# Two of four q/k stores moved to the scalar engine's queue, and the expert phase's first rows waited for inside it

## The edit

`phase_qkv` stores two batches instead of three. The stores of batches 2 and 3 are issued by ScalarE at the head of the attention phase. At the end of attention VectorE computes the slots of batch 3's first half (`locate`) before it takes the output of the unit before. GpSimd waits there for the sends of earlier batches and not for its last eight; `phase_experts1` waits for those in SyncE's queue, between the weights and the rows of block 0, and in GpSimd's queue ahead of its next sends. There GpSimd sends the rows of the last half before the results of block 0. Two buffers that these sends read (`parcel` and the index) are kept beyond the attention phase.

```diff
--- before.py
+++ after.py
@@ -980,7 +980,7 @@
             def _(sp):
                 for dst, src in loads:
                     sp.dma_start(dst, src).then_inc(s_w, 16)
-                for b in range(B - 1):
+                for b in range(B - 2):
                     sp.wait_ge(s_split, 2 * (b + 1) * BG)
                     store_batch(sp, part, dram, s_store, b)
                     if b == 0:
@@ -1320,7 +1320,7 @@
     return nc.tensor.matmul(dst[:, 0:(n + 1) * E], k.all_one[:], earlier, start=False, stop=True, skip_group_check=True)
 
 
-def phase_attention(k, V, C, part, dram, bufs, s_store, s_begin, s_slot, packed, rows, s_pads, before, route_w, signals, taken, plan):
+def phase_attention(k, V, C, part, dram, bufs, s_store, s_begin, s_slot, packed, rows, s_pads, before, route_w, signals, taken, plan, parcel, half_index):
 
 
 
@@ -1344,7 +1344,6 @@
         halfmax, top, rest = tmp("halfmax", [P, 2, TOPS, 2]), tmp("top", [P, 2, GT * 4]), tmp("rest", [P, GT * 4])
         mparts = tmp("mparts", [P, 2, GT, 12], BF16)
         mrows = tmp("mrows", [12, 2, GN], BF16)
-        parcel = tmp("parcel", [P, 6 * F1])
         raw = parcel[:, 0:2 * F1].rearrange("p (i f) -> p i f", i=2)
         halves = parcel[:, 2 * F1:].bitcast(F32R).rearrange("p (i n f) -> p i n f", i=2, n=2)
         s_raw, s_halves, s_packed, s_high = k.sems("pk", "raw halves packed high")
@@ -1357,6 +1356,7 @@
         space = part[:].rearrange("p a b c s -> p (a b c s)").bitcast(F32)
         wide = [space[:, 2 * TB * RW + i * S:2 * TB * RW + (i + 1) * S] for i in range(4)]
         whole, first = Routing(k, ph, "early", TB, space, wide), Routing(k, ph, "half", GT, parcel[:], wide)
+        first.index = half_index
         z = Plan(k, ph, "plan1", taken, plan)
 
         def routing(j):
@@ -1403,7 +1403,6 @@
                                      k.ins["L1_ffn_W2"][e].rearrange("(c f) d -> f c d", f=P)).then_inc(s_raw, 16)
 
                 fill_slot(sp, bufs, dram, s_slot[1], 0, 1)
-                store_batch(sp, part, dram, s_store, B - 1)
                 max_rows(0)
                 for slot in range(PART_SLOTS):
                     sp.wait_ge(s_store[slot], STORES * len(range(slot, B, PART_SLOTS)))
@@ -1520,8 +1519,8 @@
                     if b >= 0 and at == 6:
                         send(b, 8, 16)
                 weigh(B - 1)
+                pool.wait_ge(s_sent, POOL_SENDS[B - 1])
                 send(B - 1, 0, 2 * GT)
-                pool.wait_ge(s_sent, POOL_SENDS[B])
 
             @block.tensor
             def _(pe):
@@ -1709,6 +1708,8 @@
                     act.wait_ge(s_chosen, count(DVE_CHOICES, j, "shift"))
                     nc.scalar.activation(r.scr["p"][:], r.scr["p"][:], ACT.Exp).then_inc(s_taken, 1)
 
+                for b in (B - 2, B - 1):
+                    store_batch(act, part, dram, s_store, b)
                 k.load_table(ACT.Exp)
                 rows_out(0, p_max)
                 for u in range(HALVES):
@@ -1805,14 +1806,15 @@
                         locate(b)
                     if u == LAST + 6:
                         shift(B - 1)
+                    if u == LAST + 7:
+                        locate(B - 1)
                     if u:
                         normalise(u - 1)
+                    if u == LAST + 7:
+                        dve_have(k, chain_r, z, first.rank[0:1, GT, :], True)
+                        dve_plan(k, chain_r, z, 0, EARLY)
                     if u == LAST + 6:
                         choose(B - 1)
-                    if u == LAST + 7:
-                        locate(B - 1)
-                        dve_have(k, chain_r, z, first.rank[0:1, GT, :], True)
-                        dve_plan(k, chain_r, z, 0, EARLY)
                     for n in range(TOPS // 2):
                         if u + 2 < HALVES:
                             tops(u + 2, n)
@@ -1907,9 +1909,12 @@
                     wait_pos(sp, s_yT, n - WT_RING + 1)
                     sp.dma_start(w[:, n % WT_RING, 0:WUSED].bitcast(F32), packed[ds(e, 1), :, 0:WUSED].rearrange("o p w -> p (o w)")).then_inc(s_w[n % WT_RING], 16)
 
+                weights(0)
+                sp.wait_ge(s_rest, POOL_SENDS[B])
                 for n in range(EARLY):
                     token_rows(n)
-                    weights(n)
+                    if n + 1 < EARLY:
+                        weights(n + 1)
                 for n in range(EARLY, NB):
                     if n == EARLY:
                         sp.wait_ge(s_chosen, count(DVE_CHOICES, B, "plan"))
@@ -2043,13 +2048,13 @@
                 pool_rows(k, r, tile0).then_inc(s_norm, 1)
                 pool.wait_ge(s_piece, count(PE_PIECES, B, "features"))
                 pool_features(k, pool, chain, r, b)
-                results_of(0)
                 pool.wait_ge(s_chosen, count(DVE_CHOICES, B, "pick"))
                 pool_weights(k, pool, chain, r, tile0)
                 pool.wait_ge(s_chosen, count(DVE_CHOICES, B, "index"))
+                pool.wait_ge(s_rest, POOL_SENDS[B])
                 for i in range(2 * GT):
                     pool_send(k, r, rows, i, s_rest)
-                for n in range(1, NB):
+                for n in range(NB):
                     results_of(n)
 
             @block.vector
@@ -2129,6 +2134,7 @@
         before = k.sb("before", [P, 2, E], BF16)
         plan, taken = k.sb("plan", [1, 2, NB], mybir.dt.int32), k.sb("taken", [1, E])
         signals = k.sems("route", "piece taken chosen scaled sent")
+        parcel, half_index = k.sb("parcel", [P, 6 * F1]), k.sb("half_index_kept", [P, 2, GT], U32)
         route_w = (k.w_out, k.w_route, k.b_gated)
 
         def tensor(stack, name, shape, dt=F32):
@@ -2161,7 +2167,7 @@
 
             C = k.HT[:].rearrange("p (t d) -> p t d", d=D)
             phase_attention(k, V, C, part, (q_dram, k_dram), bufs, s_store, s_begin, s_slot, packed, rows, s_pads, before, route_w,
-                            signals, taken, plan)
+                            signals, taken, plan, parcel, half_index)
         phase_experts1(k, C, rows, packed, results, plan, taken, before, route_w, signals)
```

## What the kernel has to compute

```python
h = _layernorm(x) * (1 + ca) + sa
q, k, v = (_split_heads(h @ w.T + bias, 16) for w, bias in projections)   # q also / sqrt(8)
attn = softmax(einsum("bhqd,bhkd->bhqk", q, k))
x = x + ga * (einsum("bhqk,bhkd->bhqd", attn, v) merged @ out_w.T + out_b)
h = _layernorm(x) * (1 + cb) + sb
P = softmax(h @ Wg); mask = one_hot(top_k(P, 2)).sum(-2); P_norm = P * mask / sum(P * mask)
y_e = gelu(h @ W1[e] + b1[e]) @ W2[e] + b2[e]          # for each of 8 experts
x = x + gb * sum_e y_e * P_norm[..., e]
```

## Where the time went without the edit

| what | us |
|---|---|
| time before, median of 3 (lowest, highest) | 1362.54 (1361.81, 1367.5) |
| profiled execution: its own time, and its span | 1362.16, 1360.4 |
| VectorE's maxima (L1736), first and last start | 399.5, 1106.1 |
| routing ranks of batch 3's first half copied by ScalarE (L1705), end | 1123.66 |
| first product of block 0 in the expert phase (L753), start | 1158.37 |
| second plan copied by VectorE (L1295), start | 1205.26 |
| TensorE turns the rows of block 7 (L1971), start | 1213.31 |
| busy over the span: PE, DVE, ACT, POOL | 82%, 78%, 65%, 35% |

### Its profile

One profiled execution on the slowest core, in us unless ns is written; L12 is line 12 of the kernel. 1 busy time (PEld: TensorE's weight loads), 2 busy tenths in 40 slices (PEclk: granted clock), 3 DMA queues, 4 the chain that ended last, 5 costly groups with the idle time before them and its releaser, 6 DMA issues. The chain is left out here.

```text
span 1360.4 us, 23482 instructions
## 1 busy us (share of the span) xinstructions
PE 1113.4 (82%) x8582; PEld 549.6 (40%) x8582; DVE 1062.8 (78%) x1703; ACT 889.8 (65%) x1621; POOL 470.8 (35%) x627
## 2 busy tenths in 40 slices
PE   3475589999646999999989999989999896869990
PEld 3343267777421333332322333323323232658880
DVE  4587767777578999998799988989898972767763
ACT  3342344444532988987778987868878784858870
POOL 2212235555610133132305204024022083376663
PEclk9699799999765999999899999989989997979995
DMA  3994000000273223321001100102000012668755
GB/s 149 409 408 173 34 0 1 0 0 0 71 266 113 67 68 118 118 76 51 2 26 61 50 4 25 48 18 72 25 2 2 2 60 81 229 239 280 267 171 186
DMA packets 51100, 135.12 MB, mean 99 GB/s; under 512 B 9946, under 2 KB 16242, under 8 KB 46896
## 3 DMA queue, kind: packets, MB, share of 16 engines
q1 hardware_dynamic: 34912, 81.11, 17.4%
q10 hardware_dynamic: 10064, 39.85, 7.3%
q0 software_dynamic: 6016, 12.74, 2.6%
HBM read 62.87 MB, written 72.25 MB: 99 GB/s over the span
## 5 line engine op out<-in xcount | busy, mean ns | idle before, releaser
L1736 DVE TENSOR_REDUCE halfmax<-p_m 128x2 f32<-128x1024 f32 x512 | 600.6, 1218 | 52.8 <-PE p_m L1568 47.6
L1721 ACT ACTIVATE prob<-p_s 128x512 f32<-128x512 f32 x1024 | 551.9, 595 | 115.5 <-PE p_s L1584 94.5
L1595 PE MATMUL p_out<-prob,Vs 128*32 128x256 f32 x4096 | 336.6, 401 | 24.1 <-ACT xn L1684 16.1
L1568 PE MATMUL p_m<-K,Q 48*128 48x512 bf16 x1024 | 210.0, 407 | 47.4 <-DVE halfmax L1736 31.2
L1584 PE MATMUL p_s<-Q,K 51*128 51x512 bf16 x1024 | 214.2, 390 | 1.4 <-DMA Q<-mrows 1.1
L1595 PEld LDWEIGHTS p_out<-prob,Vs 128*32 128x32 f32 x4096 | 82.3, 109 | 204.4 <-issue 121.3
L1568 PEld LDWEIGHTS p_m<-K,Q 48*128 48x128 bf16 x1024 | 49.8, 93 | 252.0 <-issue 141.9
L873 POOL TENSOR_TENSOR mid_parts<-hT,mid_parts 128x512 fp32r<-128x512 f32 x64 | 83.9, 1311 | 91.5 <-ACT mid_parts L798 91.4
L2035 POOL DMA_INDIRECT results<-scaled,index x92 | 96.1, 1044 | 54.3 <-DVE scaled L2075 30.6
L1584 PEld LDWEIGHTS p_s<-Q,K 51*128 51x128 bf16 x1024 | 84.3, 95 | 41.9 <-ACT prob L1721 20.9
L1444 POOL TENSOR_TENSOR mparts<-top,ones 128x16 bf16<-128x16 f32 x32 | 7.7, 241 | 256.4 <-DVE top L1742 234.1
(11 more groups left out here) (418 smaller groups left out, 1805.5 us busy)
## 6 DMA issues: line engine op xcount, KB each, us to landing
slot_rows<-fill ACTq DMA_DIRECT2D x1, 33800.0 KB, 89.0
w_ring<-packed_weights SPq DMA_DIRECT2D x23, 1026.5 KB, 5.6
got<-slot_rows SPq DMA_DIRECT2D x23, 520.0 KB, 6.0
packed_weights<-parcel SPq DMA_DIRECT2D x8, 1024.0 KB, 5.0
Q<-q_parts SPq DMA_DIRECT2D x64, 96.0 KB
K<-k_parts SPq DMA_DIRECT2D x64, 96.0 KB
parcel<-in_L_ffn_W SPq DMA_DIRECT2D x16, 256.0 KB, 5.4
q_parts<-part SPq DMA_DIRECT2D x4, 768.0 KB, 4.9
```

What stands on the lines that cost most here:

```text
L1568: last = nc.tensor.matmul(pair_of(("top", u, n))[:, par * GN:(par + 1) * GN], Q[rows_of, q, pair, at:at + P], K[rows_of, q, pair, kh * GN: ...
L1595: last = nc.tensor.matmul(p_out[32 * h:32 * h + 32, part * HQ:(part + 1) * HQ], Vs[:, quad(u) % 2, kt, h, :], prob[:, kt % 2, h, part * HQ ...
L1721: nc.scalar.activation(prob[:, kt % 2, h, :], score_tile(4 * kt + h)[:, :], ACT.Exp).then_inc(s_exp, 1)
L1736: nc.vector.tensor_reduce(halfmax[:, u % 2, n, :], pair_of(("top", u, n))[:, :].rearrange("p (a s) -> p a s", a=2), AX_X, ALU.max).then_in ...
```

## On the chip

Change in run time: -0.91%.

The changed kernel takes 1351.83 us (median of 4 runs, 1348.13 to 1355.58), the kernel before 1364.65 us beside it (4 runs, 1361.81 to 1367.5). The ratio is 0.9909, with a 95% interval from 0.9883 to 0.9935: about 12.4 us less (8.9 to 16.0), where 12.5 were forecast. The profiled execution took 1355.58 us, its span is 1353.8 us.

What follows compares the result with a forecast made beforehand. Two borders where every engine waits for the last were taken to cost time, with VectorE's maxima pacing the stretch after the first. Sum: 1362.5 - 6.5 (first border) - 6 (second) = 1350 us, range 1345.5 to 1356.

Steps and rivals of the forecast that it cites:

- The first border: Before the attention: with batch 2's stores gone from SyncE, it opens at about 392.2 instead of 398.8, 6.5 us sooner.
- the tail: Second border through block 0's rows and their split: forecast to give 6 us of the total gain.
- the twelve stores: Head of the attention: ScalarE issues them in about 15.7 us, until 408, before its first real work at 413.3.
- The second border: Between attention and experts: it opens at about 1140.6 instead of 1148.9, as GpSimd's last sends need not land first.
- The early computation of the slots: End of attention: VectorE computes GpSimd's index 4.7 us sooner, so the sends end at 1137.6.
- The rows of block 0: Start of the experts: turned at 1154.5 before, they come some 5 us sooner.
- their split: Block 0's rows: their split no longer queues behind the residual and its statistics, giving about 1 us more.
- a landing near 4 us after the output (1144.2): Last sends of the attention: they end at 1137.6 and land near 1144.2, before SyncE loads block 0's rows.
- the 5.0 of the forecast: SyncE's request for block 0's rows: it needs about 1 us after the landing near 1144.2; compute ends at 1140.2.
- The wait before block 7: Expert phase: it stays, hanging on the second plan and not on the sends that GpSimd now issues first.
- the second plan: Expert phase, on VectorE: made at the same point of its order as before, it keeps the wait before block 7.

## Afterwards

### Why the prediction was right, and which of its steps missed

The kernel became about 12.4 us faster (ratio 0.9909, interval 0.9883 to 0.9935, that is 8.9 to 16.0 us), and 12.5 us were forecast. The main cause is that two borders between blocks, at which every engine waits for the last one, open sooner. At the first, the opening moved from 7.0 to 0.35 us after VectorE's last split; at the second, the first product of the experts moved from 18.1 to 12.65 us after the attention's last output. Each part of the change alone makes the kernel faster: the first border's alone 7.0 us (4.2 to 9.7), the tail's alone 9.8 us by its ratio (6.0 to 13.7), where its trace accounts for 5.5 us up to block 0 and 0.5 up to block 7. That the total came within 0.1 us of the forecast is luck in part, as two of the steps below were wrong in mechanism.

Point by point:

- The first border would open 6.5 us sooner, since SyncE's issue of batch 2's stores was what it waited for. Right: 6.7 us, and the attention behind it kept its 741 us.
- ScalarE would issue the twelve stores in 15.7 us and still have time. Right in the outcome: they took 14.5 us (from 398.0 to 412.5), and 5.0 us were left. Not foreseen was that SyncE's eight loads, issued at the same time, took 10.3 us in place of 7.2. ScalarE's queue is not what matters: with the stores issued by SyncE behind those loads, the kernel took 1349.5 us, and the first maxima's rows started 21.0 us after the border opened, as in the changed kernel.
- The second border would open at once, at about 1140.6, 0.4 us after the attention's last output. This is the step that failed. It opened 2.2 us after that output, and it was not the output that it waited for. The prediction had put the whole 6.6 us between GpSimd's last send and the old opening down to the landing of that send. The traces' semaphore records have it landed 1.5 to 1.6 us after its issue in all eight profiled kernels. What follows is GpSimd's DRAIN at the end of the block. In the five kernels in which GpSimd no longer waits for the landing, the drain ended 4.65 us after the issue of the last send and the border opened at 4.89; in the three that wait, the drain started behind the landing, took 4.64 us, and the border opened at 6.61 to 6.64. So dropping that wait won only 1.7 us at the border.
- The early computation of the slots would let the sends, and with them the rows of block 0, come 4.7 us sooner. Right, and it is nearly the whole gain of the tail: alone in the kernel before, it brought block 0 forward by 4.75 us (ratio 0.9971, interval 0.995 to 0.9992). With it alone undone in the changed kernel, block 0 came 4.8 us later, which leaves 0.7 us of the tail's 5.5.
- The rows of block 0 would be turned 5 us sooner, and their split, freed from the queue behind the residual, would give 1 us more: 6 in all. It was 4.3 and 1.2, so 5.5. Step by step: the last send ended 4.7 us sooner; from there to the request for the rows it took 7.1 us instead of 7.6; but from the request to their turning it took 5.6 us instead of 4.65. The prediction had the rows wait for a landing near 4 us after the output (1144.2). They did not: the last send had landed 5.6 us before the request. The request came 1.2 us behind that for block 0's weights, the same distance as between the two requests before, when nothing was waited for between them. So putting the weights first gave back 1.2 of the 1.7 us won at the opening. All the same the request stood 4.4 us after the output, 0.6 sooner than the 5.0 of the forecast. The further 1.0 us, from the request to the turning, was not in the forecast either, and the two errors nearly cancel. It came in every kernel that loads block 0's 1 MB of weights ahead of the rows (5.6 to 5.7 us in four, 5.2 in one, against 4.64 and 4.65 in the three with the rows first). Rows first, with the rest of the change kept, was not tried. The 1.2 us of the split are the other side of this delay. VectorE's residual starts 5.9 us after the opening in both kernels; the rows were turned 5.7 us after it before, and so were split behind the residual and its statistics, and are turned 7.8 us after it now, when these are done. So rows first would win at most 2.2 us and lose the split's 1.2 again, some 1 us in all, an estimate from these rows.
- The wait before block 7 would stay, as it hangs on the second plan. Right: TensorE waited 8.6 us there (before 9.7). The stretch up to it became 1.0 us shorter, which was not forecast. With the results of block 0 sent first again it grew by 1.8 us, and there a VectorE instruction with a median of 0.68 us once took 3.44 us beside GpSimd's work on the payload; before the change it took 3.45 us. With the new order that work runs earlier and the longest took 1.13 us. Over all eight profiled kernels the stretch took 54.9 to 55.7 us with the old order and 53.9 to 54.4 with the new one; that this one instruction is the whole reason is likely, but not shown.

The sum: 6.7 us at the first border, 0.3 within the attention, 5.5 from the last output to block 0, 1.0 from there to block 7, less 1.0 in the stretch to the end, is 12.5 us. Against the forecast the first border gave 0.2 more and block 0 0.5 less, and the three small terms, none of them forecast, add up to 0.3. That the last stretch grew in this pair of traces is not explained; it ranged from 145.1 to 148.1 us over the profiled executions.

### What to carry to other kernels

At a border where all engines wait, find the engine whose queue opens last, and count the issue of its transfers as work: stores that nobody needs yet belong behind the border, in any queue that has the time. When GpSimd's sends end last, find the step that starts them sooner: here that brought 4.75 us, while all else that was changed around them brought 0.7. Before a wait for a landing is blamed for a late border, look up when the landing came: here it was there after 1.5 of 6.6 us, and the rest was GpSimd's drain, which stays when the wait goes. And count what is put ahead of a request in its queue: the weights ahead of the rows cost more than half of what the earlier opening gave.

### What the runs showed of the hardware that was not expected

A border did not open when GpSimd had issued its last indirect send, although nothing in the program waited for its landing: it opened 4.89 us after that issue in five kernels out of five. The traces' own records show a DRAIN of GpSimd at the end of the block, which ended 4.65 us after the issue and so 3.2 us after the landing. Where the kernel waits for the landing first, the drain still took 4.64 us behind it. What it does in that time, no record shows. At the first border, with no sends in the block, GpSimd's drain was over before the last split, and the opening came 0.35 us after VectorE.

SyncE's loads of K took a median of 1.39 us each to issue beside ScalarE's stores, and 0.69 us where SyncE was alone (the kernel with all stores in SyncE's queue). ScalarE's twelve stores were not slower for it: they took 14.5 us, and 14.4 in SyncE's queue alone. A second queue is not needed for slow loads: in the kernel before, SyncE's second and third loads, right behind its own stores, took 1.36 and 1.19 us. Whether the queue or the stores' traffic slows them is open. Side by side the twenty issues took 14.5 us, in one queue 20.4. The Trainium skill says that DMAs started by different engines run on the same 16 DMA engines, and that starting them from several engines saves only the time of starting them (DMA: Bandwidth & Descriptors, section "Issuing engines are not separate DMA queues"). The trace agrees: 5.9 us of issue were saved, and the first maxima's rows came no sooner for it.

A VectorE subtraction with both inputs in SBUF took 3.44 and 3.45 us beside four GpSimd operations that read SBUF too, where its median is 0.68. The Trainium skill says that such a pair contends for a shared pair of ports, held for a whole instruction (SBUF — State Buffer, section "SBUF: two separate sides"). The trace agrees that the two exclude each other. In the kernel that sends block 0's results first again, the subtraction's row starts at 1179.85, while GpSimd was issuing an indirect send until 1180.40, and ends at 1183.29, beside the last of the four, which took 0.59 us where its like took 0.31. So VectorE waited through at least three instructions of GpSimd that followed each other. In the changed kernel the same subtraction, met by one of them, took 1.08 us.
